# A transformer block on eight cores: reciprocal and sigmoid as exp of a negative logarithm, loads over two queues, and a new order of all steps

## Chip, cores and metric

One Trainium2 chip, all 8 cores. Each core works on one batch element of 1024 tokens x 128 features with the same program; the cores exchange nothing. The metric is the device time in microseconds of the slowest core.

## The reference, cut to what matters

```python
x = x + 0.5 * ffn(layernorm(x))          # mixture of 8 experts, top 2 of them kept
x = x + attention(layernorm(x))          # RWKV time mixing
x = x + 0.5 * ffn(layernorm(x))          # the same feed-forward weights

def ffn(x):
    scores = x @ gate_w + gate_b
    comb = scores where in the two largest of the 8, else 0
    h = relu(x @ w1[e] + b1[e])          # 128 -> 128, for each expert e
    return sum over e of comb[:, e] * (h @ w2[e] + b2[e])

def attention(x):
    x_sh = x shifted by one token
    key, value = x * tmk + x_sh * (1 - tmk), x * tmv + x_sh * (1 - tmv)
    receptance = sigmoid(x * tmr + x_sh * (1 - tmr))
    k, v, r = key @ Wk.T, value @ Wv.T, receptance @ Wr.T
    # for each token in turn
    q = maximum(u + k, w); e1 = exp(-w - q); e2 = exp(u + k - q)
    a = e1 * a + e2 * v;   b = e1 * b + e2;   wkv = a / b
    return (wkv * r) @ Wo.T + bo
```

All is float32.

## The kernel before

A core's 1024 tokens are four units of 256 tokens, a unit is two tiles of 128. There are three phases: feed-forward 0, attention, feed-forward 1. The work is cut into small steps with a name and a number, as `up.13` or `scanB.2`. One string, `ORDER`, lists all of them; each engine walks it and issues the steps that are its own, in that order. So the string fixes each engine's in-order queue; between engines only semaphores wait. Phases of different units overlap: while unit 0 is in attention, units 1 to 3 still are in feed-forward 0.

For feed-forward steps the number is `(phase * 4 + unit) * 4 + pair`, where a pair is two experts: `up.0` to `up.15` are phase 0, `up.16` to `up.31` phase 1. For the others it is the unit; a digit in the name is the phase (`yT0`, `yT1`), `L` is the normalization ahead of attention.

- `stat`, `mom` (VectorE), `rstd` (GpSimd, with `neg` and a shift where ScalarE normalizes), `norm` (VectorE or ScalarE): layer normalization.
- `yT`, `y2T` (TensorE): transposition. `hi` (ScalarE) and `lo` (VectorE) split the result into two parts, `w1hi` and `w1lo` do this for w1.
- `score`, `sc`, `best`, `comb`, `cs`, `cT`, `cC`, `bias`, `xb`: gate, top two, the experts' biases b2, added to the residual (XB).
- `up` (TensorE, six matmuls 128x256 into one of three Z banks), `relu` (ScalarE, two activations), `down` (TensorE, four float32 matmuls, eight records in the trace, into one of two O banks). Its outputs are weighted and added either by `sum` (VectorE, four instructions) or, for the eight pairs in `SCALED`, by `wa` (ScalarE, four), `fold` and `join` (GpSimd).
- `x1b` (GpSimd), `y2` (ScalarE), `diff`, `mix_k`, `mix_v`, `mix_r`, `kv` (TensorE, keys and values into bank AT), `dec` (ScalarE, four activations for e1 and e2), `scanB`, `ev`, `scanA` (VectorE), `rcp0`, `rcp1` (VectorE, reciprocals of b, half a unit each), `wkv` or `wkvP` (the product a * 1/b, on VectorE or GpSimd), `tanh`, `r` (TensorE, over AT's keys), `wkvr` (VectorE), `o` (TensorE, into bank TR), `x2` (VectorE): attention.

The sigmoid is 0.5 * (1 + tanh(x / 2)): ScalarE makes the tanh (`tanh`), and the rest is folded into the weights: `wrh` halves Wr, `rsum` (TensorE) sums its rows, `rsumC` copies that sum, and `wkvr` adds it to r before it multiplies by wkv:

```python
nc.vector.scalar_tensor_tensor(out=wkvr[:, toks(u)], in0=AT_K, scalar=r_half_sum[:, 0:1], in1=wkv[:, toks(u)],
                               op0=ALU.add, op1=ALU.mult).then_inc(wkvr_made, 1)
```

SyncE's queue loads x of unit 0, w1 in three pieces, w2, x of units 2 and 3, the attention weights; ScalarE's queue loads `pack` (b1, the gate's weights and the per-feature vectors), x of unit 1, b2. TensorE runs filler matmuls (`BUSY`) until unit 0's first normalization is done. SyncE stores each tile of the result when its last `sum` is done.

Of the kernel before, what the change touches and what calls it, by code (L numbers as in the profile page):

```python
# [7 lines left out]
P = 128  # L8
# [19 lines left out]
BUSY = {"ident": 5, "x": 0, "stats": 1, "moments": 2, "rstd": 1, "turn": 1}  # L28
# [3 lines left out]
SCALED = (((), (1,), (0, 1), (0, 1)), ((0,), (0,), (0,), ()))  # L32

NORM_ON_ACT = [('0', 1), ('0', 2), ('1', 0), ('1', 1), ('1', 2), ('L', 1), ('L', 2), ('L', 3)]

ORDER = """
zero.1 zero.0 stat0.0 mom0.0 rstd0.0 vectors.0 gatew.0 norm0.0 w1hi.0 yT0.0 w1lo.0 hi0.0 lo0.0 up.0 w1hi.1 score0.0
relu.0 w1lo.1 stat0.1 up.1 w1hi.3 mom0.1 w1hi.2 neg0.1 w1lo.3 rstd0.1 relu.1 w1lo.2 up.3 sc0.0 best0.0 up.2 comb0.0
norm0.1 stat0.2 cs0.0 down.0 stat0.3 b2hi.0 mom0.3 relu.3 mom0.2 yT0.1 rstd0.3 wrh.0 cT0.0 b2lo.0 rsum.0 down.1
hi0.1 rsumC.0 neg0.2 cC0.0 lo0.1 relu.2 rstd0.2 norm0.3 bias0.0 up.6 xb0.0 sum.0 score0.1 relu.6 up.5 norm0.2 sc0.1  # L40
down.2 sum.1 relu.5 up.7 best0.1 sum.2 down.3 relu.7 comb0.1 up.4 sum.3 cs0.1 yT0.2 relu.4 down.5 x1b.0 statL.0
hi0.2 cT0.1 momL.0 down.4 lo0.2 cC0.1 rstdL.0 wa.5 up.10 normL.0 score0.2 relu.10 fold.5 up.8 sc0.2 join.5 best0.2
y2T.0 comb0.2 relu.8 bias0.1 down.6 cs0.2 xb0.1 y2.0 sum.4 up.9 up.11 relu.9 sum.6 down.8 relu.11 diff.0 down.7
mix_k.0 wa.8 mix_v.0 yT0.3 mix_r.0 kv.0 hi0.3 sum.7 fold.8 down.9 join.8 dec.0 statL.1 x1b.1 cT0.2 down.10 momL.1
negL.1 lo0.3 rstdL.1 wa.9 scanB.0 up.13 ev.0 tanh.0 rcp1.0 down.11 fold.9 cC0.2 relu.13 rcp0.0 join.9 bias0.2 up.14
normL.1 xb0.2 r.0 relu.14 scanA.0 up.12 sum.10 score0.3 relu.12 y2T.1 up.15 sc0.3 y2.1 wkv.0 down.12 diffP.1 best0.3
wkvr.0 relu.15 comb0.3 mix_k.1 o.0 cs0.3 wa.12 mix_v.1 sum.11 kv.1 fold.12 cT0.3 x2.0 down.13 dec.1 x1b.2 statL.2
stat1.0 join.12 down.14 momL.2 mom1.0 negL.2 neg1.0 cC0.3 mix_r.1 rstd1.0 wa.13 bias0.3 scanB.1 ev.1 tanh.1 down.15
rcp1.1 fold.13 norm1.0 join.13 rcp0.1 yT1.0 r.1 hi1.0 rstdL.2 xb0.3 lo1.0 up.19 scanA.1 normL.2 sum.14 up.16 wkvP.1
relu.19 y2T.2 wkvr.1 score1.0 y2.2 sum.15 up.18 relu.16 diffP.2 o.1 relu.18 mix_v.2 up.17 mix_k.2 x2.1 x1b.3 kv.2  # L50
sc1.0 relu.17 best1.0 stat1.1 down.16 dec.2 comb1.0 mom1.1 cs1.0 statL.3 down.17 neg1.1 mix_r.2 rstd1.1 momL.3 wa.16
cT1.0 scanB.2 ev.2 norm1.1 rcp0.2 fold.16 down.18 cC1.0 join.16 negL.3 tanh.2 yT1.1 rcp1.2 bias1.0 r.2 hi1.1 rstdL.3
lo1.1 up.22 xb1.0 scanA.2 up.20 normL.3 sum.17 wkvP.2 up.21 relu.20 wkvr.2 y2T.3 score1.1 sum.18 y2.3 down.20
relu.21 diffP.3 sc1.1 relu.22 o.2 mix_k.3 best1.1 down.19 mix_v.3 comb1.1 x2.2 kv.3 cs1.1 wa.20 mix_r.3 stat1.2
cT1.1 up.23 dec.3 mom1.2 fold.20 sum.19 down.21 join.20 neg1.2 store.0 cC1.1 scanB.3 rstd1.2 tanh.3 bias1.1 down.22
relu.23 xb1.1 ev.3 sum.21 norm1.2 r.3 yT1.2 rcp1.3 down.23 hi1.2 lo1.2 up.24 sum.22 up.25 relu.24 rcp0.3 score1.2
relu.25 down.24 scanA.3 sc1.2 wkvP.3 up.27 best1.2 comb1.2 up.26 wkvr.3 cs1.2 wa.24 sum.23 o.3 cT1.2 relu.26 fold.24
x2.3 store.1 down.25 cC1.2 stat1.3 relu.27 join.24 mom1.3 bias1.2 down.26 rstd1.3 xb1.2 sum.25 norm1.3 sum.26 yT1.3
down.27 hi1.3 lo1.3 score1.3 up.28 sc1.3 best1.3 up.29 comb1.3 relu.28 sum.27 cs1.3 up.30 relu.29 cT1.3 down.28
store.2 cC1.3 relu.30 bias1.3 down.29 xb1.3 sum.28 up.31 relu.31 sum.29 down.30 sum.30 down.31 sum.31 store.3  # L60
# [10 lines left out]
def macaron_kernel(nc, x, packed, w1, w2, b2, att_w, out):  # L71
# [13 lines left out]
    def scaled(j):  # L85

        f, u, p = split(j)
        return p in SCALED[f][u]

    def summed(f, u):  # L90

        return [j for j in range((f * UNITS + u) * PAIRS, (f * UNITS + u + 1) * PAIRS) if not scaled(j)]
# [13 lines left out]
    def halves_inverted(u):  # L106
        return max(nth_of(("rcp0", "rcp1"), f"rcp{k}", u) for k in range(TILES))

# [4 lines left out]
        "AT": {"rsum": "rsumC", "kv": "ev", "r": "wkvr"},  # L113
# [10 lines left out]
    with ExitStack() as ctx:  # L124
# [26 lines left out]
        minus_half = sb("minus_half", [P, TILES])  # L151
        table_in = sb("table_in", [P, 1])
# [35 lines left out]
        r_half_w = sb("r_half_w", [P, P])  # L188
        r_ones = sb("r_ones", [P, 1])
        r_half_sum = sb("r_half_sum", [P, 1])  # L190
# [5 lines left out]
        B_ = sb("B_", [P, T])  # L196
        rcp = sb("rcp", [P, T])
# [12 lines left out]
        w2_in = sem("w2_in")  # L210
# [4 lines left out]
        zeroed = sem("zeroed")  # L215
        ident_made = sem("ident_made")
# [16 lines left out]
        rstd_made = {k: sem(f"rstd_made_{k}") for k in LN}  # L233
        neg_made = {k: sem(f"neg_made_{k}") for k in LN}
# [32 lines left out]
        r_half_made = sem("r_half_made")  # L267
        r_ones_set = sem("r_ones_set")
        r_sum_full = sem("r_sum_full")
        r_sum_made = sem("r_sum_made")  # L270
# [9 lines left out]
        b_made = sem("b_made")  # L280
        rcp_made = sem("rcp_made")
# [36 lines left out]
        def sums(j):  # L318

            f = split(j)[0]  # L320
            mine = [i for s, i in order if s == "sum" and split(i)[0] == f]
            return PAIR * TILES * mine.index(j)

        def o_emptied(j):
            if scaled(j):
                return scaled_made, nth("wa", j)
            return sum_step[split(j)[0]], sums(j) + PAIR * TILES

        def ffn_made(f, u):

            return sum_step[f], sums(summed(f, u)[-1]) + PAIR * TILES

        EMPTIED_BY = {"y2": yT_made, "x2": x2_made, "rsumC": r_sum_made, "ev": ev_made, "wkvr": wkvr_made}
# [14 lines left out]

        def normed(k, u):
            return (normed_act[k] if (k, u) in NORM_ON_ACT else normed_dve[k]), norm_count(k, u)  # L350
# [10 lines left out]
        def load(queue, u):  # L361
            queue.dma_start(X0[:, here(u)], x_t[:, here(u)]).then_inc(x_in[u], 16)
# [4 lines left out]
        def _(sp):  # L367
            load(sp, 0)
            for lo, hi in ((0, 1), (1, 2), (2, 4)):
                part = slice(lo * PAIR, hi * PAIR)  # L370
                started = sp.dma_start(w1_f[:, part], w1[:, part])
                started.then_inc(w1_in[lo], 16)
            sp.dma_start(w2_f[:], w2).then_inc(w2_in, 16)
            load(sp, 2)
            load(sp, 3)
            sp.dma_start(att_T[:], att_w).then_inc(att_in, 16)
# [11 lines left out]
        def _(pool):  # L388
            nc.gpsimd.memset(table_in[:], 0.0)
            nc.gpsimd.memset(minus_half[:], -0.5)  # L390
            nc.gpsimd.memset(r_ones[:], 1.0).then_inc(r_ones_set, 1)
# [80 lines left out]

        @block.scalar
        def _(act):
            act.wait_ge(zeroed, 1)
            nc.scalar.activation(table_out[:], table_in[:], ACT.Exp)
            act.dma_start(pack[:], packed).then_inc(pack_in, 16)
            load(act, 1)
# [472 lines left out]
```

## Time and profile before

| what | value |
|---|---|
| median of 3 runs | 93.75 us (92.93 to 96.1) |
| the profiled execution's own time | 93.16 us |
| its span, slowest core (core 5) | 91.3 us |
| spans of the other cores | 88.6 to 90.7 us |
| busy in core 5's span: TensorE, VectorE, ScalarE, GpSimd | 79.6, 74.6, 56.5, 38.4 us |

The profile shows one execution; busy time is the time in which an engine has at least one instruction under way. PE is TensorE's matmul, PEld its weight load, DVE VectorE, ACT ScalarE, POOL GpSimd, SP SyncE. Matmuls overlap in their records, so TensorE's busy time is an upper bound of its work. PEclk is the granted clock as a share of 2.4 GHz.

### The profile page before, as it was taken

Reading aid. Unit: us, or ns where it says so; the run is one execution under the profiler, and the core shown is the slowest. Engines: PE = TensorE matmul, PEld = TensorE weight load, DVE = VectorE, ACT = ScalarE, POOL = GpSimd, SP = SyncE. Lnnn points to the kernel's source line nnn. Section 1 sums busy time; section 2 is a strip of 40 time slices with the busy share of each in tenths; the row PEclk is TensorE's granted clock in tenths of the full one; section 3 lists DMA queues with packets and bytes.
Section 4 is the critical chain, followed back from the end, with each engine's and each line's share of the span. In section 5 each row is a group of like instructions: output and inputs, shape, how many; then the busy total and the mean of one; then the engine's idle time right before and its main releaser. Section 6 shows DMA issues by size and latency. Waiting matters only on the chain.

```text
span 91.3 us, 2024 instructions; the slowest of 8 cores (88.6 to 91.3 us)
## 1 busy us (share of the span) xinstructions
PE 79.6 (87%) x582; PEld 73.7 (81%) x582; DVE 74.6 (82%) x296; ACT 56.5 (62%) x159; POOL 38.4 (42%) x90
## 2 busy tenths in 40 slices
PE   2958999999999999998799896999989976699840
PEld 2947999999999998997568786899869966599640
DVE  0366482999589999999999899999999997965991
ACT  6013693676876699789829789397954491146300
POOL 6520437002770497058885358842830365010000
PEclk9997557999999999999999999999999999999996
DMA  1778600000000000000000000000000010002001
GB/s 37 121 205 270 228 0 0 0 4 7 0 0 4 0 7 4 0 0 0 4 0 7 0 0 0 0 0 0 29 29 0 7 36 29 0 0 65 0 0 57
DMA packets 3179, 2.62 MB, mean 29 GB/s; under 512 B 304, under 2 KB 2784, under 8 KB 3168
## 3 DMA queue, kind: packets, MB, share of 16 engines
q1 hardware_dynamic: 2688, 2.23, 7.9%
q10 hardware_dynamic: 480, 0.26, 1.9%
q8 instruction: 5, 0.08, 0.4%
q14 instruction: 6, 0.05, 0.2%
HBM read 1.96 MB, written 0.52 MB: 27 GB/s over the span
## 4 chain that ended last, share of the span: by engine, by line
DVE 30%; PE 29%; issue 15%; POOL 13%; ACT 5%; DMA 5%; DVEq 0%; POOLq 0%
DVE OUT L702 13%; PE O L879 9%; DMA pack<-packed 5%; PE Z L853 5%; PE Z L857 4%; PE Z L854 4%; POOL XA L445 3%; POOL fold L431 3%; PE TR L818 2%; POOL rstd_L L410 2%; DVE X L702 2%; DVE comb L666 2%; DVE XB L677 2%; POOL X1B L450 1%; ACT y_hi L519 1%
## 5 line engine op out<-in xcount | busy, mean ns | idle before, releaser
L879 PE MATMUL O<-w_f,H 128*128 128x128 f32 x252 | 34.3, 282 | 2.7 <-ACT S L496 1.5
L879 PEld LDWEIGHTS O<-w_f,H 128*128 128x128 f32 x252 | 31.3, 195 | 4.4 <-issue 4.3
L534 ACT ACTIVATE H<-Z,pack 128x256 f32<-128x256 f32 x64 | 26.4, 477 | 11.7 <-PE Z L857 11.7
L853 PE MATMUL Z<-y_hi,w_hi 128*128 128x256 f32 x64 | 20.8, 325 | 0.3 <-ACT y_hi L519 0.2
L857 PE MATMUL Z<-y_lo,w_hi 128*128 128x256 f32 x64 | 19.4, 303 | 0.0
L854 PE MATMUL Z<-y_hi,w_lo 128*128 128x256 f32 x64 | 18.8, 294 | 0.0
L853 PEld LDWEIGHTS Z<-y_hi,w_hi 128*128 128x128 f32 x64 | 13.1, 204 | 1.1 <-ACT y_hi L519 1.1
L857 PEld LDWEIGHTS Z<-y_lo,w_hi 128*128 128x128 f32 x64 | 13.1, 204 | 0.6 <-DVE y_lo L631 0.5
L854 PEld LDWEIGHTS Z<-y_hi,w_lo 128*128 128x128 f32 x64 | 13.1, 205 | 0.0
L702 DVE SCALAR_TENSOR_TENSOR OUT<-O,comb,OUT 128x128 f32<-128x128 f32 x42 | 12.6, 344 | 0.6
L702 DVE SCALAR_TENSOR_TENSOR X<-O,comb,X 128x128 f32<-128x128 f32 x36 | 10.2, 342 | 0.2
L496 ACT ACTIVATE S<-O,comb 128x128 f32<-128x128 f32 x32 | 9.1, 373 | 1.9 <-DVE comb L666 1.8
L423 POOL CAST comb_split<-comb 128x32 fp32r<-128x32 f32 x8 | 1.8, 226 | 16.6 <-DVE comb L666 16.6
L431 POOL TENSOR_TENSOR fold<-S 128x256 f32<-128x256 f32 x8 | 6.0, 750 | 5.7 <-ACT S L496 5.5
L519 ACT ACTIVATE y_hi<-TR 128x256 fp32r<-128x256 f32 x8 | 3.1, 384 | 7.0 <-PE TR L818 7.0
L750 DVE RECIPROCAL rcp<-B_ 128x128 f32<-128x128 f32 x8 | 7.2, 928 | 0.0
L410 POOL TENSOR_TENSOR rstd<-var_eps,minus_half 128x2 f32<-128x2 f32 x8 | 6.2, 774 | 0.7
L818 PE MATMUL TR<-ident,Y 128*128 128x128 f32 x16 | 3.3, 286 | 3.0 <-DVE Y L623 2.4
L800 PE MATMUL O<-ident 128*128 128x128 f32 x20 | 4.3, 382 | 1.7 <-POOL ident L394 1.6
L598 DVE BATCH_NORM_STATS2 st<-X 128x6 f32<-128x128 f32 x16 | 3.7, 280 | 2.2 <-DMA X<-x 2.2
L800 PEld LDWEIGHTS O<-ident 128*128 128x128 f32 x20 | 3.9, 287 | 1.9 <-POOL ident L394 1.6
L818 PEld LDWEIGHTS TR<-ident,Y 128*128 128x128 f32 x16 | 1.8, 140 | 4.0 <-DVE Y L623 2.8
(100 smaller groups left out, 141.7 us busy)
## 6 DMA issues: line engine op xcount, KB each, us to landing
w_f<-w SPq DMA_DIRECT2D x1, 512.0 KB, 7.4
out<-OUT SPq DMA_DIRECT2D x8, 64.0 KB, 1.6
X<-x SPq DMA_DIRECT2D x3, 128.0 KB, 7.2
w_f<-w SPq DMA_DIRECT2D x2, 128.0 KB, 4.8
w_f<-w SPq DMA_DIRECT2D x1, 256.0 KB, 6.6
att_T<-att_w SPq DMA_DIRECT2D x1, 256.0 KB, 6.9
X<-x ACTq DMA_DIRECT2D x1, 128.0 KB, 5.1
pack<-packed ACTq DMA_DIRECT2D x1, 78.5 KB, 4.3
```

The lines of the kernel that those rows point to most:

```text
L410: nc.gpsimd.tensor_tensor(rstd[k][:, here(u)], var_eps[k][:, here(u)], minus_half[:], ALU.pow).then_inc(rstd_made[k], 1)
L431: nc.gpsimd.tensor_tensor(fold[:, n % S_RING], S[:, n % S_RING, 0:UNIT], S[:, n % S_RING, UNIT:2 * UNIT], ALU.add).then_inc(fold_made, 1)
L496: last = nc.scalar.activation(S[:, n % S_RING, at:at + P], o_bank(j)[:, at:at + P], ACT.Copy, scale=comb[f][:, u * TILES + c, e:e + 1])
L534: last = nc.scalar.activation(h_slot(j)[:, toks(k)], z_bank(j)[:, toks(k)], ACT.Relu, bias=b1_col[:, e:e + 1])
L702: nc.vector.scalar_tensor_tensor(out=dst[:, t], in0=out_bank(j, c)[:, k * UNIT + c * P:k * UNIT + (c + 1) * P], scalar=comb[f][:, t, e:e + ...
L750: nc.vector.reciprocal(rcp[:, n], B_[:, n]).then_inc(rcp_made, 1)
L800: nc.tensor.matmul(O[0][:, 0:P], ident[:], ident[:], start=True, stop=True)
L818: last = nc.tensor.transpose(TR[:, c * P:(c + 1) * P], Y[k][:, n], ident[:])
L853: nc.tensor.matmul(z, w1_hi[:, e], y_hi[f][:, toks(u)], start=True, stop=False)
L854: nc.tensor.matmul(z, w1_lo[:, e], y_hi[f][:, toks(u)], start=False, stop=False)
L857: last = nc.tensor.matmul(z, w1_hi[:, e], y_lo[f][:, toks(u)], start=False, stop=True)
L879: last = nc.tensor.matmul(out_bank(j, c)[:, at:at + P], h_slot(j)[:, at:at + P], w2_f[:, PAIR * p + k], start=True, stop=True)
```

## The change

- ScalarE makes 1/b as exp(-log b): steps `lnB` and `rcp`, a whole unit each. VectorE's `rcp0` and `rcp1` are gone.
- ScalarE makes the sigmoid as exp(-log(1 + exp(-x))): steps `sgE`, `sgL`, `sgX`. `tanh`, `wrh`, `rsum` and `rsumC` are gone, and `wkvr` is a plain product.
- The loads are spread otherwise over SyncE's and ScalarE's queues, w2 in two pieces.
- `ORDER` is new for all engines.
- TensorE waits for the free bank before it waits for the input. `SCALED` lists experts instead of pairs, the same ones (16 of 64 expert-and-unit cases, always both of a pair). `FILL` (filler matmuls) and `RSTD_ON_ACT` (inverse deviation on ScalarE) are new and empty.

```diff
+FILL = {}
+SYNC_LOADS = ('x.0', 'w1.11', 'w1.23', 'w2.01', 'w2.23', 'x.3', 'att')
+ACT_LOADS = ('w1.00', 'pack', 'x.1', 'x.2', 'b2')
-SCALED = (((), (1,), (0, 1), (0, 1)), ((0,), (0,), (0,), ()))
+SCALED = (((), (2, 3), (0, 1, 2, 3), (0, 1, 2, 3)), ((0, 1), (0, 1), (0, 1), ()))
+RSTD_ON_ACT = []
 ORDER = """
-zero.1 zero.0 stat0.0 mom0.0 rstd0.0 vectors.0 gatew.0 norm0.0 w1hi.0 yT0.0 w1lo.0 hi0.0 lo0.0 up.0 w1hi.1 score0.0
-relu.0 w1lo.1 stat0.1 up.1 w1hi.3 mom0.1 w1hi.2 neg0.1 w1lo.3 rstd0.1 relu.1 w1lo.2 up.3 sc0.0 best0.0 up.2 comb0.0
...
-y2T.0 comb0.2 relu.8 bias0.1 down.6 cs0.2 xb0.1 y2.0 sum.4 up.9 up.11 relu.9 sum.6 down.8 relu.11 diff.0 down.7
-mix_k.0 wa.8 mix_v.0 yT0.3 mix_r.0 kv.0 hi0.3 sum.7 fold.8 down.9 join.8 dec.0 statL.1 x1b.1 cT0.2 down.10 momL.1
-negL.1 lo0.3 rstdL.1 wa.9 scanB.0 up.13 ev.0 tanh.0 rcp1.0 down.11 fold.9 cC0.2 relu.13 rcp0.0 join.9 bias0.2 up.14
-normL.1 xb0.2 r.0 relu.14 scanA.0 up.12 sum.10 score0.3 relu.12 y2T.1 up.15 sc0.3 y2.1 wkv.0 down.12 diffP.1 best0.3
...
-x2.3 store.1 down.25 cC1.2 stat1.3 relu.27 join.24 mom1.3 bias1.2 down.26 rstd1.3 xb1.2 sum.25 norm1.3 sum.26 yT1.3
-down.27 hi1.3 lo1.3 score1.3 up.28 sc1.3 best1.3 up.29 comb1.3 relu.28 sum.27 cs1.3 up.30 relu.29 cT1.3 down.28
-store.2 cC1.3 relu.30 bias1.3 down.29 xb1.3 sum.28 up.31 relu.31 sum.29 down.30 sum.30 down.31 sum.31 store.3
+zero.0 zero.1 stat0.0 mom0.0 rstd0.0 w1hi.0 norm0.0 vectors.0 yT0.0 gatew.0 w1lo.0 hi0.0 lo0.0 w1hi.1 up.0 w1lo.1
+score0.0 stat0.1 relu.0 up.1 mom0.1 sc0.0 rstd0.1 w1hi.2 best0.0 w1hi.3 w1lo.2 relu.1 comb0.0 up.2 neg0.1 w1lo.3
...
+lo0.3 cT0.1 down.4 cC0.1 join.5 wa.8 bias0.1 cs0.2 up.11 xb0.1 fold.8 sum.4 down.6 relu.11 join.8 y2T.0 up.12 sum.6
+y2.0 down.9 relu.12 diff.0 mix_k.0 down.7 wa.9 mix_v.0 mix_r.0 kv.0 sum.7 sgE.0 fold.9 sgL.0 score0.3 dec.0 up.13
+x1b.1 statL.1 sc0.3 join.9 up.15 best0.3 comb0.3 relu.13 cT0.2 momL.1 down.12 negL.1 rstdL.1 scanB.0 relu.15 down.10
+ev.0 cC0.2 wa.12 scanA.0 cs0.3 bias0.2 up.14 xb0.2 normL.1 fold.12 sum.10 down.11 sgX.0 join.12 lnB.0 r.0 relu.14
+sum.11 y2T.1 down.13 rcp.0 y2.1 wkv.0 down.15 diffP.1 wkvr.0 wa.13 mix_v.1 o.0 mix_k.1 fold.13 x2.0 kv.1 stat1.0
...
+stat1.3 cs1.2 mom1.3 sum.23 rstd1.3 cT1.2 up.26 wa.24 store.1 down.25 norm1.3 cC1.2 relu.26 fold.24 yT1.3 bias1.2
+hi1.3 down.26 join.24 lo1.3 xb1.2 up.30 sum.25 score1.3 relu.30 up.28 sc1.3 best1.3 up.29 relu.28 comb1.3 sum.26
+cs1.3 down.27 relu.29 cT1.3 down.28 sum.27 cC1.3 bias1.3 xb1.3 store.2 down.29 sum.28 up.31 sum.29 down.30 relu.31
+sum.30 down.31 sum.31 store.3
 """
...
         def _(act):
+            load(act, ACT_LOADS[0])
             act.wait_ge(zeroed, 1)
             nc.scalar.activation(table_out[:], table_in[:], ACT.Exp)
-            act.dma_start(pack[:], packed).then_inc(pack_in, 16)
-            load(act, 1)
-            act.wait_ge(b2_zeroed, 1)
-            act.dma_start(b2_f[0:SPLITS * TILES * E], b2).then_inc(b2_in, 16)
+            for what in ACT_LOADS[1:]:
+                load(act, what)
...
-            def receptance(u):
+            def sigmoid_exp(u):
                 act.wait_ge(mix_made["r"], nth("mix_r", u))
-                nc.scalar.activation(rec[:, toks(u)], mixed_in["r"][:, toks(u)], ACT.Tanh, scale=0.5).then_inc(rec_made, 1)
+                nc.scalar.activation(rec_log[:, toks(u)], mixed_in["r"][:, toks(u)], ACT.Exp, scale=-1.0).then_inc(rec_exp_made, 1)
+
+            def sigmoid_log(u):
+                if u == 0:
+                    act.wait_ge(columns_set, 2)
+                act.wait_ge(rec_exp_made, nth("sgE", u))
+                nc.scalar.activation(rec_log[:, toks(u)], rec_log[:, toks(u)], ACT.Ln, bias=one_col[:, 0:1]).then_inc(rec_log_made, 1)
+
+            def sigmoid(u):
+                act.wait_ge(rec_log_made, nth("sgL", u))
+                nc.scalar.activation(rec[:, toks(u)], rec_log[:, toks(u)], ACT.Exp, scale=-1.0).then_inc(rec_made, 1)
+
+            def denominator_log(u):
+
+                act.wait_ge(b_made, nth("scanB", u))
+                nc.scalar.activation(log_b[:, toks(u)], B_[:, toks(u)], ACT.Ln).then_inc(log_b_made, 1)
+
+            def reciprocal(u):
+                act.wait_ge(log_b_made, nth("lnB", u))
+                nc.scalar.activation(rcp[:, toks(u)], log_b[:, toks(u)], ACT.Exp, scale=-1.0).then_inc(rcp_made, 1)
...
-                nc.vector.scalar_tensor_tensor(out=wkvr[:, toks(u)], in0=AT_K, scalar=r_half_sum[:, 0:1], in1=wkv[:, toks(u)],
-                                               op0=ALU.add, op1=ALU.mult).then_inc(wkvr_made, 1)
+                nc.vector.tensor_tensor(wkvr[:, toks(u)], AT_K, wkv[:, toks(u)], ALU.mult).then_inc(wkvr_made, 1)
...
             def down(j):
                 f, u, p = split(j)
-                pe.wait_ge(w2_in, 16)
+                output_bank_free(j)
+                fill("down", j, o_bank(j))
+                pe.wait_ge(w2_in[piece("w2", p)], 16)
                 pe.wait_ge(relu_made, nth("relu", j))
-                output_bank_free(j)
```

In ScalarE's new order the steps of the attention stand in this sequence, with the others between them: `sgE.0 sgL.0 dec.0 sgX.0 lnB.0 rcp.0 dec.1 sgE.1 sgL.1 lnB.1 rcp.1 sgX.1 sgE.2 sgL.2 dec.2 sgX.2 lnB.2 rcp.2 sgE.3 sgL.3 sgX.3 dec.3 lnB.3 rcp.3`.

## Rows read from the trace of the kernel before

**Rows 1.** The table of cores: span and mean granted clock of TensorE.
```profile
core 1: 88.7 us, clock 1.000
core 5: 91.3 us, clock 0.955
```

**Rows 2.** Busy time by stretch, core 5: length, PE, PEld, DVE, ACT, POOL busy, PEclk, DMA share, GB/s.
```profile
6.50:15.60 9.10, 8.81 (x46) 8.46 (x46) 5.24 (x28) 4.89 (x14) 3.59 (x9) 0.62 0.41 131
15.60:30.70 15.10, 15.04 (x129) 14.74 (x129) 13.19 (x57) 11.24 (x33) 4.18 (x11) 1.00 0.01 2
30.70:78.35 47.65, 42.68 (x323) 38.51 (x320) 45.70 (x166) 34.69 (x101) 26.82 (x51) 1.00 0.03 7
78.35:91.30 12.95, 9.13 (x72) 8.41 (x72) 8.61 (x34) 3.74 (x10) 0.44 (x2) 0.95 0.07 22
```

**Rows 3.** The same for core 1, cut at the same steps.
```profile
28.20:75.70 47.50, 42.49 (x320) 38.35 (x318) 45.55 (x165) 34.52 (x101) 26.84 (x51) 1.00 0.03 7
```

**Rows 4.** Groups by line and shape, core 5: busy us, mean ns, idle before.
```profile
L750 DVE RECIPROCAL rcp<-B_ 128x128 f32<-128x128 f32 x8 | 7.2, 928 | 0.0
L766 DVE SCALAR_TENSOR_TENSOR wkvr<-AT,r_half_sum,wkv 128x256 f32<-128x256 f32 x4 | 1.9, 476 | 0.0
L772 DVE TENSOR_TENSOR X<-TR,X1B 128x256 f32<-128x256 f32 x4 | 1.7, 414 | 0.0
L543 ACT ACTIVATE mixed_r<-mixed_r 128x256 f32<-128x256 f32 x4 | 1.7, 428 | 0.0
L554 ACT ACTIVATE e<-e 128x256 f32<-128x256 f32 x4 | 1.7, 415 | 0.0
L556 ACT ACTIVATE e<-e,neg_2w 128x256 f32<-128x256 f32 x4 | 2.0, 503 | 0.0
L539 ACT ACTIVATE yT<-TR 128x256 f32<-128x256 f32 x4 | 1.5, 382 | 0.0
L702 DVE SCALAR_TENSOR_TENSOR OUT<-O,comb,OUT 128x128 f32<-128x128 f32 x42 | 12.6, 344 | 0.6
L496 ACT ACTIVATE S<-O,comb 128x128 f32<-128x128 f32 x32 | 9.1, 373 | 1.9 <-DVE comb L666 1.8
L534 ACT ACTIVATE H<-Z,pack 128x256 f32<-128x256 f32 x64 | 26.4, 477 | 11.7 <-PE Z L857 11.7
L476 ACT ACT_TABLE_LOAD x1 | 1.3, 1283 | 0.7 <-PEq L943 0.7
```

**Rows 5.** TensorE on core 1 in order of time: start, us, instruction, idle before.
```profile
9.84 0.36 PE L853 MATMUL Z<-y_hi,w_hi 128*128 128x256 f32 x1 [0.64 <-DVE w_lo L576]
...
11.34 1.05 PE L879 MATMUL O<-w_f,H 128*128 128x128 f32 x8
12.23 0.38 PE L818 MATMUL TR<-ident,Y 128*128 128x128 f32 x2
```

**Rows 6.** The start on core 5 in order of time.
```profile
1.06 0.42 ACTq L477 DMA_DIRECT2D pack<-packed  x1
4.33 0.72 POOL L410 TENSOR_TENSOR rstd<-var_eps,minus_half 128x2 f32<-128x2 f32 x1
5.39 0.16 DVE L580 TENSOR_TENSOR u_minus_w<-pack 128x1 f32<-128x1 f32 x1 [1.45 <-DMA pack<-packed]
5.88 0.60 DVE L623 TENSOR_SCALAR Y<-X,mv,rstd 128x128 f32<-128x128 f32 x2
```

**Rows 7.** The page's DMA line: tenths busy in 40 slices of 2.28 us.
```profile
DMA  1778600000000000000000000000000010002001
```

**Rows 8.** The chain that ended last, its last pieces and `yT1.3`.
```profile
78.35 0.44 PE TR L818 x2
...
88.98 0.35 DVE OUT L702
```

**Rows 9.** The longest waits of TensorE in the middle, core 5: total us, times, longest.
```profile
PE TR L818 <- DVE Y L623: 2.4, 2, 1.5
PE O L879 <- ACT S L496: 1.5, 3, 0.9
```

## What it will do: the prediction, made before the kernel was run

> **What bounds the kernel now.** I read first the table of cores [rows 1]: core 1 takes 88.7 us at the full granted clock, the slowest, core 5, takes 91.3 us at a mean granted clock of 0.955. All sums below are for core 5, whose span stands 1.86 us under its execution's 93.16 us; the median of the three runs is 93.75 us, 0.59 us above that execution.
>
> Second, the busy time by stretch [rows 2]. I cut where the work changes: 6.5 us (first transposition of unit 0), 30.7 us (TensorE's `kv.0` starts at 30.88), 78.35 us (`yT1.3`, the last transposition), end. From 6.5 to 30.7 TensorE has work nearly without a gap (8.81 of 9.10 us, 15.04 of 15.10 us): that stretch is TensorE's. In the 47.65 us of the middle, where four units go through attention while feed-forward work fills in, VectorE is busy 45.70 us, 96%; TensorE shows 42.68 us and ScalarE 34.69 us. So VectorE bounds the middle. In the last 12.95 us TensorE shows 9.13 and VectorE 8.61 us: a short chain of both.
>
> Third, the same table for core 1 [rows 3]: its middle is 47.50 us, the same, but it gets there 2.5 us earlier. Core 5 lost this at the start: 0.8 us before its first transposition, and the rest between 6.5 and 15.6 us, where the granted clock was 0.62 (about half of those 9.1 us at 1.2 instead of 2.4 GHz). I keep that loss in the forecast, as the change leaves the filler matmuls of `BUSY` alone.
>
> **Part 1: reciprocals off VectorE.** Eight reciprocals at 0.928 us, together 7.2 us, all in the middle, disappear from VectorE [rows 4]. `wkvr` becomes a plain product of the same size as `x2`: 4 x (0.476 - 0.414) = 0.25 us less. `wrh` and `rsumC` (0.35 us) and the two matmuls of `rsum` (0.3 us) leave the first stretch.
>
> **Part 2: what ScalarE takes.** Per unit, tanh (0.428 us) goes; two exps without a bias vector, one log with one, then a log and an exp come. The traced exp of the decays costs 0.415 us without and 0.503 us with a bias vector [rows 4]. No log is in the trace; I take an exp of the same shape, and as bounds the cheapest and dearest activation on 256 columns, 0.382 us (`y2`) and 0.503 us. So 4 x (4 x 0.415 + 0.503) = 8.65 us, less 1.7 us: +6.95 us, bounds +5.9 and +8.4 us. All of it lies in the middle, where ScalarE has 13 us free [rows 2].
>
> **Part 3: the moved steps.** Counting steps in the two orders: one `up` and one `down` more stand before `kv.0`; the middle loses two `down`, one `up`, one `relu`, one `hi`, one `lo`, one `wa`, one bias matmul, one `xb` and two `sum`; the end, from `yT1.3` on, gains one `down`, one bias matmul, one `xb`, one join and two `sum`. Prices: on core 1 two ups follow each other from 9.84 us on, a down starts at 11.34 and the step after it at 12.23 [rows 5]: 0.75 us for an up, 0.89 us for a down. A sum is 4 x 0.30 = 1.2 us, `wa` 4 x 0.284 = 1.14 us, a relu 2 x 0.41 = 0.82 us, `lo`, `xb` and `hi` about 0.4 us each [rows 4].
>
> The middle then has: VectorE 45.70 - 7.2 - 0.25 - 2.4 - 0.8 = 35.0 us; ScalarE 34.69 + 6.95 - 0.82 - 0.38 - 1.14 = 39.3 us; TensorE 42.68 - 1.78 - 0.75 - 0.1 = 40.1 us. TensorE and ScalarE are now level, and both above VectorE. If the fullest engine is used as well as VectorE was (96%), the middle takes 40.1 / 0.96 = 41.8 us. If TensorE keeps every gap it has now (47.65 - 42.68 = 4.97 us), it takes 45.1 us. Two queues that are level and hand work to each other will not reach the first, and part of the gaps, those that end on VectorE's `sum`, `stat` and `Y`, should shrink; I take the middle between the ends, 43.4 us: **-4.25 us**.
>
> First stretch: TensorE is full, so the moved up and down are on the path, +1.6 us; `rsum` gone, -0.3 us.
>
> **Part 4: the loads and the new start.** On core 5 unit 0's normalization waited for `pack`: the inverse deviation was done at 5.05 us, and `Y` began at 5.88, behind `vectors` and `gatew` [rows 6]. The new order puts `norm0.0` ahead of them, so up to 0.8 us comes back there. On core 1 there was no such wait, but TensorE stood 0.64 us for the low part of w1 [rows 5]; w1's second pair now is second on SyncE's queue instead of third. Against it: `pack` is issued one DMA issue later on ScalarE's queue (0.42 us [rows 6]), and w1's first pair now starts together with unit 0's x rather than behind it. While the weights load, the core's DMA engines are 6 to 8 tenths busy in the slices from 2.3 to 11.4 us [rows 7], so the loads wait for bytes more than for issues. The start gives between -0.8 and +0.4 us; I take -0.5 us, nearer to the gain because the wait on `pack` is in the rows of the very core that ends last. Splitting w2 adds one issue of 0.43 us on SyncE's idle queue: nothing. The waits that TensorE makes in another order (the bank before its input) are the same waits at the head of the same queue: nothing, as `FILL` and `RSTD_ON_ACT` are empty.
> The Trainium skill, "Trainium Kernel Development and Optimization", section Key Constraints, says that the queues of the several engines share the same 16 DMA engines and that a second queue only saves issue time. By that rule the loads would give nothing and only the moved `norm0.0` counts, which leaves the start at between -0.8 and 0 us on core 5.
> So first stretch and start: 1.6 - 0.3 - 0.5 = **+0.8 us**.
>
> **The end.** One down and one bias matmul more, +1.0 us for TensorE. VectorE gets two sums and an `xb` more: 8.61 + 2.8 = 11.4 us; with 0.8 us from `yT1.3` until its first `lo` (the transposition 0.44, `hi` 0.38) and 2.0 us from the last sum's end (89.33) to the span's end [rows 8] that is 14.2 us against 12.95. So **+1.2 us**, bounds +0.9 and +1.5.
>
> **Sum.** 0.8 - 4.25 + 1.2 = -2.25 us: 93.16 becomes 90.9 us, and on the median 93.75 becomes **91.5 us**.
>
> **Rivals.**
> *TensorE's gaps stay.* Its longest waits in the middle end on ScalarE's scaled outputs (1.5 us in three) and on `Y` (one of 1.5 us) [rows 9], and the change speeds neither: `wa` now stands in a fuller queue. Then the middle is 45.1 us: -2.55 + 2.0 = -0.55, 93.2 us. For it: on core 1 the longest gaps are just these. Against it: ScalarE's wait ahead of those is for `comb` of VectorE, which is relieved.
> *ScalarE becomes the bound, the slower case.* Its queue is in order. `lnB.u` waits at its head for `scanB.u`, `sgX` and `rcp` for the step before; behind them stand relus (`relu.14` behind `lnB.0`), and with three Z banks a late relu stops `up`. ScalarE idles 12.96 us of the middle now, mostly for TensorE. It decides from 6.35 us of idle time that is latency and stays: 39.3 + 6.35 + 2.0 = 47.65, the break-even. If all 12.96 stays, the middle is 52.3 us, +4.6 + 2.0: 100.3 us. I price the case half way between, 9.7 us of idle time: +3.3 us, 97.1 us. Against it: most of this idle time is the wait of H for Z (11.7 us over the span [rows 4]), that is, ScalarE being ahead, which extra work fills.
> *The tables are switched.* If exp and log can't stand in one loaded table, ScalarE's order has seven groups of logs among the exps, so 14 loads at 1.283 us [rows 4], 18.0 us: ScalarE's middle is at least 57.3 us, +9.65 + 2.0 = 105.4 us. The trace of before has one load and only exp, tanh and simple functions, so it can't show this.
> The Trainium skill, "ScalarE: Activation LUTs", section Table sets, says that one shipped set holds both exp and log, so that a kernel needing both has one load; by that rule the switched case doesn't occur. It also puts a switch with its drain at 2.66 us, by which 14 would be an estimated 37 us.
> *The floor is reached.* Middle 41.8 us, the start at its better bound: -5.85 + 1.6 = -4.25, 89.5 us.
>
> **Chances.** Forecast (90.3 to 92.7 us) 0.51; TensorE's gaps stay 0.25; floor 0.10; ScalarE the bound 0.10; tables switched 0.04. About 2% (1.9 us) is what a measurement of this kernel can tell from no change. Faster by over 2% is under 91.87 us: 0.42 of the forecast, all of the floor, 0.02 of the first rival: 0.54. Slower: 0.14 from the two rivals and 0.01: 0.15. Same: 0.31. The range runs from the floor with a better end (89.0) to the first rival with the worse bounds of start and end (-2.55 + 1.75 + 1.4 = +0.6, 94.4 us), rounded to 94.5. Another draw of which core meets a low clock moves either end by about 1 us: core 5 ends 2.6 us after core 1.
>
> **What the changed profile would show.** One table load; VectorE near 35 us and ScalarE near 39 us busy between `kv.0` and `yT1.3`, this stretch at 42 to 45 us; log activations at about 0.415 us; the wait for `pack` gone ahead of `Y`; a longer end, with VectorE nearly full. I am wrong if the middle isn't shorter though VectorE is emptier: then TensorE's wait for S or Z's relu, or ScalarE's wait for `B_`, must have grown; or if the start loses what the middle gains.

## The result: 114.45 us, 22% slower

The changed kernel takes 114.45 us, median of 4 runs (113.81 to 115.73), against 94.31 us of the kernel before (92.93 to 96.1, 4 runs): ratio 1.224, 95% interval 1.202 to 1.246. The forecast was 91.5 us, the range ended at 94.5 us. The case that came is the one I gave 0.04: ScalarE's tables are switched. (ScalarE takes a function from a table that has to be loaded; a load is an instruction on its queue.) Ratios and their intervals leave out executions, some per cent longer, in which one die shows a lower granted clock than the other, while medians are over all. Each ratio is taken to executions of the kernel before from the same session.

The table of cores after, where [rows 1] had 88.7 and 91.3 us:
```profile
core 1: 109.9 us, clock 0.922
core 5: 111.9 us, clock 0.934
```
Core 5 by stretch, cut at the same steps as [rows 2] (columns as there):
```profile
6.80:33.80 27.00, 25.79 (x188) 25.00 (x187) 19.89 (x91) 18.13 (x52) 8.94 (x21) 1.00 0.14 48
33.80:98.00 64.20, 46.38 (x298) 42.53 (x297) 39.56 (x150) 56.73 (x125) 23.60 (x48) 0.89 0.02 5
98.00:111.90 13.90, 10.12 (x82) 9.39 (x80) 10.11 (x39) 3.93 (x10) 1.16 (x3) 0.96 0.07 19
```
The middle is 64.2 us instead of 47.65 us. VectorE is down from 45.7 to 39.6 us there; ScalarE is up from 34.7 to 56.7 us, and TensorE's mean granted clock is 0.89. Groups by line of the page, core 5, answering to [rows 4]:
```profile
L602 ACT ACT_TABLE_LOAD x4 | 5.1, 1283 | 0.1
L615 ACT ACT_TABLE_LOAD x4 | 5.1, 1283 | 0.1
L611 ACT ACT_TABLE_LOAD x3 | 3.8, 1283 | 0.1
L641 ACT ACT_TABLE_LOAD x2 | 2.6, 1283 | 0.0
L602 ACT ACTIVATE rec_log<-rec_log,one_col 128x256 f32<-128x256 f32 x4 | 2.0, 511 | 0.0
L839 DVE TENSOR_TENSOR wkvr<-AT,wkv 128x256 f32<-128x256 f32 x4 | 1.7, 423 | 4.3 <-POOL wkv L521 2.2 <-PE AT L980 2.1
```
Thirteen loads stand here; the fourteenth is at L606, and one more, as before, is at the start (L530). ScalarE in order of time shows them in pairs, one ahead of a group of logs and one ahead of the next exp:
```profile
34.19 0.43 ACT L596 ACTIVATE rec_log<-mixed_r 128x256 f32<-128x256 f32 x1
34.70 1.28 ACT L602 ACT_TABLE_LOAD   x1
35.99 0.51 ACT L602 ACTIVATE rec_log<-rec_log,one_col 128x256 f32<-128x256 f32 x1
...
37.25 1.28 ACT L641 ACT_TABLE_LOAD   x1
38.55 0.42 ACT L641 ACTIVATE e<-e 128x256 f32<-128x256 f32 x1
...
43.12 1.28 ACT L611 ACT_TABLE_LOAD   x1
44.41 0.42 ACT L611 ACTIVATE log_b<-B_ 128x256 f32<-128x256 f32 x1
```
The first exp of this stretch ends at 34.62 us and the log begins at 35.99 us: 1.37 us for a switch. The log itself costs 0.42 us, or 0.51 us with a bias vector. What the fuller ScalarE does to the others, in the table of waits (engine, line, releaser: total us, times, longest):
```profile
DVE y_lo L720 <- ACT y_hi L571: 7.2, 4, 4.6
PE O L961 <- ACT H L586: 5.9, 2, 3.0
PE SM L946 <- ACT combT L577: 5.3, 3, 2.5
```
`y_hi`, `H` and `combT` are short ScalarE steps (`hi`, `relu`, `cC`) that stand in its in-order queue behind the loads and the attention steps; in [rows 9] no wait of TensorE for them was among the longest.

For all that follows I cut each core at three of TensorE's steps: start to `yT0`, the first stretch to `kv.0`, the middle to `yT1.3`, the end. The table gives for each stretch what the cores show that lose the least clock in it. The middles of the second, third and fourth kernel hold some us at half clock, 1.2 GHz, on every core:

| kernel | to `yT0` | first stretch | middle | end |
|---|---|---|---|---|
| before | 5.7 to 6.2 | 22.5 | 47.6 | 12.8 |
| after | 6.5 to 7.8 | 24.4 | 64.2 | 13.8 |
| one table | 6.5 to 7.5, one core 10.1 | 24.4 | 46.8 | 13.8 |
| one table, old loads | 5.7 to 6.1 | 24.0 to 24.9 | 45.5 | 13.8 |
| the same, two ScalarE steps moved, gaps filled (last version) | 5.6 to 6.0 | 24.1 to 24.9 | 44.4 | 13.8 |

### The profile page after: what moved, and what is told of

Its sections match the earlier page's. It is cut to its first block, busy times and chain, and to the rows that moved or that the text cites. A ratio compares the mean times of both kernels' runs of the same rounds, so it can differ in the third digit from the quotient of the medians.

```text
span 111.9 us, 2042 instructions; the slowest of 8 cores (109.4 to 111.9 us)
## 1 busy us (share of the span) xinstructions
PE 86.9 (78%) x580; PEld 81.0 (72%) x580; DVE 71.0 (63%) x286; ACT 80.7 (72%) x189; POOL 37.1 (33%) x91
## 4 chain that ended last, share of the span: by engine, by line
ACT 29%; PE 26%; DVE 22%; issue 13%; DMA 6%; POOL 1%; ACTq 0%; DVEq 0%; POOLq 0%
DVE OUT L792 10%; PE O L961 10%; DMA pack<-packed 6%; PE Z L934 4%; DVE X L792 4%; ACT S L548 4%; ACT H L586 4%; PE Z L938 3%; PE Z L935 3%; ACT L615 3%; ACT L602 2%; ACT L611 2%; ACT rec_log L602 2%; PE TR L896 2%; ACT Y L564 1%
## 5 line engine op out<-in xcount | busy, mean ns | idle before, releaser
L961 PE MATMUL O<-w_f,H 128*128 128x128 f32 x252 | 37.3, 300 | 7.0 <-ACT H L586 5.9
L961 PEld LDWEIGHTS O<-w_f,H 128*128 128x128 f32 x252 | 34.2, 212 | 8.7 <-issue 6.1
L935 PE MATMUL Z<-y_hi,w_lo 128*128 128x256 f32 x64 | 19.8, 309 | 0.0
L934 PEld LDWEIGHTS Z<-y_hi,w_hi 128*128 128x128 f32 x64 | 13.9, 217 | 3.3 <-issue 2.3
L938 PEld LDWEIGHTS Z<-y_lo,w_hi 128*128 128x128 f32 x64 | 13.9, 217 | 0.2
L935 PEld LDWEIGHTS Z<-y_hi,w_lo 128*128 128x128 f32 x64 | 14.0, 218 | 0.0
L720 DVE TENSOR_TENSOR y_lo<-TR,y_hi 128x256 fp32r<-128x256 f32 x8 | 3.4, 419 | 7.3 <-ACT y_hi L571 7.2
L873 PE MATMUL O<-ident 128*128 128x128 f32 x20 | 5.3, 444 | 2.2 <-POOL ident L439 1.6
L946 PE MATMUL SM<-b_split,combT 128*128 128x256 f32 x8 | 2.9, 364 | 5.3 <-ACT combT L577 5.3
L521 POOL TENSOR_TENSOR wkv<-A_,rcp 128x256 f32<-128x256 f32 x3 | 2.2, 728 | 11.5 <-ACT rcp L615 11.5
```

Of the source, the lines that this page charges most:

```text
L873: nc.tensor.matmul(bank[:, 0:P], ident[:], ident[:], start=True, stop=True)
L934: nc.tensor.matmul(z, w1_hi[:, e], y_hi[f][:, toks(u)], start=True, stop=False)
L935: nc.tensor.matmul(z, w1_lo[:, e], y_hi[f][:, toks(u)], start=False, stop=False)
L938: last = nc.tensor.matmul(z, w1_hi[:, e], y_lo[f][:, toks(u)], start=False, stop=True)
L961: last = nc.tensor.matmul(out_bank(j, c)[:, at:at + P], h_slot(j)[:, at:at + P], w2_f[:, PAIR * p + k], start=True, stop=True)
```

## Experiments

**One table, and the parts apart.** The edit of the first is one line ahead of the first exp:
```diff
+            nc.scalar.preload_act_table_set("natural_log_exp_and_others")
             nc.scalar.activation(table_out[:], table_in[:], ACT.Exp)
```


> The changed kernel with one table that holds both exp and log, loaded by hand at the start; nothing else differs. Theory T (the table loads are the loss): ScalarE loses 14 x 1.28 = 18 us of loads, and the time comes to what was forecast without switches, 90 to 94 us. Rival S (ScalarE's in-order queue with the added steps is the bound, with or without loads): only part comes back, 97 to 105 us. Rival O (the new order itself is bad): over 100 us.

96.96 us, 1.028 (1.017 to 1.039). One load is left, and nothing else differs. So the switches cost 17.5 of the 20.1 us, 1.25 us each, lost clock included; the rest of the change, without them, is still slower. Core 1, the middle (31.60) and the end:
```profile
31.60:78.40 46.80, 43.00 (x299) 39.49 (x299) 38.67 (x150) 38.24 (x112) 24.61 (x49) 0.93 0.03 7
78.40:92.20 13.80, 10.05 (x82) 9.32 (x80) 10.11 (x39) 3.91 (x10) 1.16 (x3) 0.95 0.07 19
```

The lower clock of this middle, 0.93, is part of its 46.8 us. From 48 to 52 us the clock is 0.50 on core 1; on core 7 it is 0.71 and then 0.50, and the middle is 45.5 us.

The second has the arithmetic of before, in the new order and with the new loads:
```diff
-... sum.7 sgE.0 fold.9 sgL.0 score0.3 ... sgX.0 join.12 lnB.0 ... down.13 rcp.0 ...
+... sum.7 tanh.0 fold.9 score0.3 ... join.12 ... down.13 rcp1.0 rcp0.0 ...
```


> The kernel before with the new order and the new loads, but its own arithmetic: tanh on ScalarE, reciprocals on VectorE (the two halves where the new order has rcp). One table set. Theory T: the order was made for other queues, VectorE keeps 7.2 us that the order doesn't plan for, so 93 to 97 us, near the kernel before. Rival O: over 100 us.

101.05 us, 1.074 (1.064 to 1.083); middle 50.3 to 51.7 us, 2.7 us and more above before. The new order is bad for the old arithmetic.

The third has the new arithmetic, in one table, in the order and with the loads of before. Each step stands in the place of the one that it replaces:
```diff
-ev.1 tanh.1 down.15 rcp1.1 fold.13 norm1.0 join.13 rcp0.1
+ev.1 sgE.1 sgL.1 sgX.1 down.15 lnB.1 fold.13 norm1.0 join.13 rcp.1
```


> The kernel before in its own order and with its own loads, with the new arithmetic (sgE, sgL, sgX where tanh stood, lnB and rcp where the two reciprocals stood) and one table that holds exp and log. Theory T: VectorE loses 7.2 us of work in the stretch that it bounds, ScalarE takes 7 us into its idle time: 90 to 94 us. Rival S: ScalarE's fuller queue costs more than VectorE gains, 96 us or more.

99.28 us beside 93.98 us by the medians. The one execution that enters a ratio took 97.14 us, against 93.78 us some 3.6% more. The middle is 50.7 us on the two cores at full clock and up to 52.0 us on the others; on those two cores the end is as before, 13.0 us, and the first stretch 22.3 and 23.5 us. The new order with the old arithmetic and the new arithmetic in the old order are each slower than both together.

The fourth has the first's one table and the loads of before:
```diff
-SYNC_LOADS = ('x.0', 'w1.11', 'w1.23', 'w2.01', 'w2.23', 'x.3', 'att')
-ACT_LOADS = ('w1.00', 'pack', 'x.1', 'x.2', 'b2')
+SYNC_LOADS = ('x.0', 'w1.00', 'w1.11', 'w1.23', 'w2.03', 'x.2', 'x.3', 'att')
+ACT_LOADS = ('pack', 'x.1', 'b2')
```


> The changed kernel with one hand-loaded table, and the loads as before. Set against the run with one table and the new loads it gives the worth of the new loads alone: by the forecast's step between 0.8 us slower and 0.4 us faster than that run; by the profile after, where the first inverse deviation came later than before, up to 1 us faster.

96.31 us, 1.024 (1.017 to 1.031). The start is that of before again (`yT0` at 5.7 to 6.1 us), the middle 45.5 us on six cores and 46.7 and 47.1 us on the two that lose more clock in it. So of the 1.3 us between this middle and the 46.8 us of the first experiment at least a part is clock; why the half clock lasts longer there is not shown.

**Loads put into the kernel before.** A load by hand ahead of `tanh` and behind it (shown), and likewise around the second half of `dec` for three units, 14 in all:
```diff
+                nc.scalar.preload_act_table_set("exp_and_others")
                 nc.scalar.activation(rec[:, toks(u)], mixed_in["r"][:, toks(u)], ACT.Tanh, scale=0.5).then_inc(rec_made, 1)
+                nc.scalar.preload_act_table_set("exp_and_others")
```


> The kernel before, unchanged but for 14 further loads of its own table on ScalarE: around each of the four tanh, and around the second half of dec for units 0 to 2. 14 x 1.28 = 18 us on ScalarE, which has 13 us free in the middle. If a load costs the path its full time, +14 to +18 us, 108 to 112 us; if half hides in ScalarE's idle time, +5 to +9 us, 99 to 103 us; if they hide, 94 to 96 us.

118.79 us, 1.271 (1.267 to 1.275): 25.3 us for 14 loads, 1.8 us each and more than the 18 us that the loads last. The middle is 68.7 to 71.5 us at the same arithmetic; the mean granted clock falls to between 0.85 and 0.91. A group of them:
```profile
L544 ACT ACT_TABLE_LOAD x4 | 5.1, 1283 | 0.1
```

**The new loads alone.** The kernel before with the two new lists:
```diff
+SYNC_LOADS = ('x.0', 'w1.11', 'w1.23', 'w2.01', 'w2.23', 'x.3', 'att')
+ACT_LOADS = ('w1.00', 'pack', 'x.1', 'x.2', 'b2')
```


> The kernel before with only the loads changed (w1's first pair first on ScalarE's queue, pack behind it, w2 in two). By the forecast's step 0.8 us faster to 0.4 us slower; by the profiles after, where unit 0's x landed 1 to 4 us later, 1 to 2 us slower: 95 to 96 us.

95.33 us, 1.021 (1.016 to 1.025). Middle and end are unchanged, and the first stretch is on most cores (22.4 to 22.9 us, 23.6 and 24.0 us on two); `stat0.0` begins at 3.8 to 6.7 us instead of 3.0. VectorE's wait on core 3 for unit 0's x:
```profile
DVE st L614 <- DMA X<-x: 5.8, 1, 5.8
```
On the same core before it was 2.2 us. x is still first on SyncE's queue and is issued at 0.73 us as before; only now the 128 KB of w1's first pair start on the other queue in the same moment. That these delay x fits the rows; no run moves them alone.

**Which engine bounds the middle.** Four runs take work off one engine or two in the old order and put nothing in its place. The reciprocals left out, a multiplied by b:
```diff
-                nc.vector.tensor_tensor(wkv[:, toks(u)], A_[:, toks(u)], rcp[:, toks(u)], ALU.mult).then_inc(wkv_made, 1)
+                nc.vector.tensor_tensor(wkv[:, toks(u)], A_[:, toks(u)], B_[:, toks(u)], ALU.mult).then_inc(wkv_made, 1)
```


> The kernel before with the eight reciprocals left out (a is multiplied by b instead of by 1/b) and nothing put in their place, in the old order: VectorE loses 7.2 us of the middle, ScalarE gets nothing. Theory V (VectorE bounds the middle, as the forecast said): the middle falls from 47.6 us by 4 us or more, 89 to 90 us. Rival P (the middle is bound by TensorE and by waits that another order doesn't change; what the new order saved there was only the work it moved): the middle stays above 45.5 us, 92 us or more.

92.51 us, 0.995 (0.987 to 1.003). One matmul term of `up` left out:
```diff
-                    nc.tensor.matmul(z, w1_lo[:, e], y_hi[f][:, toks(u)], start=False, stop=False)
```


> The kernel before with the term of w1's low part left out: each up has four matmuls in place of six, 64 matmuls fewer, 32 of them in the middle (3.8 us), 24 before it (2.8 us), 8 after it (0.9 us). If TensorE's work bounds the middle, it falls from 47.6 by 3.5 us or more. If the chain of waits bounds it, it falls by less than 1.5 us, and only the first stretch gets shorter by its 2.8 us.

93.73 us, 0.996 (0.990 to 1.003). I had expected the first stretch to get shorter by the 2.8 us of the 24 matmuls left out there. It did not. Core 1 of before, and core 5 of this run:
```profile
5.70:28.20 22.50, 21.75 (x175) 20.68 (x175) 18.80 (x86) 16.59 (x47) 7.76 (x19) 1.00 0.18 58
5.80:28.20 22.40, 19.42 (x150) 17.58 (x151) 19.17 (x86) 16.61 (x47) 7.92 (x19) 1.00 0.17 56
```
Both edits together:


> As the run with less TensorE work, and without the eight reciprocals. If in that run VectorE took over as the bound, the middle now falls by a further 2 us or more, to 42 us; if a chain of waits bounds both, by less than 1 us.

92.90 us, 0.988 (0.980 to 0.997). And ScalarE relieved, `dec` made of two exps straight from `AT_K`, the two relus ahead of them left out (e2 shown, e1 likewise):
```diff
-                nc.scalar.activation(e2[:, n], AT_K, ACT.Relu, bias=w_minus_u[:, 0:1], scale=-1.0).then_inc(under_made, 1)
-                nc.scalar.activation(e2[:, n], e2[:, n], ACT.Exp, scale=-1.0).then_inc(e2_made, 1)
+                nc.scalar.activation(e2[:, n], AT_K, ACT.Exp, bias=w_minus_u[:, 0:1], scale=-1.0).then_inc(e2_made, 1)
```


> The kernel before with dec cut to two activations (the two exps straight from PSUM; the two relus, and with them the maximum of the reference, are left out): ScalarE loses 4 x 0.75 = 3 us in the middle, where it was busy 34.7 of 47.6 us. If ScalarE's work stands on the chain of waits, the middle falls by 1.5 to 3 us; if ScalarE's idle time is real slack, by less than 0.5 us, as with VectorE.

93.43 us beside 93.49 us by the medians: no difference to be seen. The middle of the four, one row of each kernel's table by stretch. Without reciprocals, core 5:
```profile
28.40:75.50 47.10, 42.60 (x322) 38.49 (x321) 39.45 (x158) 34.61 (x101) 26.77 (x51) 1.00 0.03 7
```
Without the term of `up`, core 5:
```profile
28.30:75.70 47.40, 40.34 (x290) 35.07 (x289) 45.45 (x166) 34.28 (x100) 27.00 (x51) 1.00 0.02 7
```
Without both, core 0:
```profile
28.30:74.90 46.60, 40.10 (x289) 35.03 (x288) 39.04 (x157) 34.23 (x100) 26.98 (x51) 1.00 0.02 7
```
With the short `dec`, core 3:
```profile
28.30:75.90 47.60, 42.87 (x321) 38.58 (x320) 45.54 (x165) 32.12 (x93) 27.30 (x51) 1.00 0.02 7
```
VectorE 6.2 us emptier gives 0.5 us; TensorE 2.2 us emptier (by busy time; by count 32 matmuls, which follow each other at 0.12 us) gives 0.2 us; both give 1.0 us; ScalarE 2.4 us emptier gives nothing. With VectorE relieved, TensorE still has this wait, for the same step. TensorE in order of time on core 1 of before:
```profile
52.93 1.13 PE L879 MATMUL O<-w_f,H 128*128 128x128 f32 x8 [0.86 <-ACT S L496]
```
and on core 5 without reciprocals, 0.12 us later:
```profile
53.05 1.13 PE L881 MATMUL O<-w_f,H 128*128 128x128 f32 x8 [0.86 <-ACT S L498]
```

**What ScalarE's additions cost in the old order.** Only the sigmoid, the reciprocals left on VectorE:
```diff
-ev.1 tanh.1 down.15 rcp1.1 fold.13
+ev.1 sgE.1 sgL.1 sgX.1 down.15 rcp1.1 fold.13
```


> Old order and old loads, reciprocals on VectorE as before, only the sigmoid as exp, log, exp, with one table. ScalarE gets 3.6 us more in the middle. If the added ScalarE work in the old order is what made the arithmetic alone slower, this gives about half of its loss: 95 to 97 us. If only lnB and rcp (which wait for a scan at the head of ScalarE's queue) cost, 93 to 94.5 us.

95.99 us, 1.036 (1.018 to 1.053); middle 49.5 us, +1.9. Only the reciprocals, one exp standing in for the sigmoid:
```diff
-ev.1 tanh.1 down.15 rcp1.1 fold.13 norm1.0 join.13 rcp0.1
+ev.1 sgX.1 down.15 lnB.1 fold.13 norm1.0 join.13 rcp.1
```


> Old order and old loads, lnB and rcp on ScalarE where the two reciprocals stood, one table; the sigmoid is left out (one exp in the place of the tanh). If the head-of-queue wait of lnB for scanB costs more than VectorE's 7.2 us bring: 96 to 98 us. If the added work alone counts: 93 to 95 us.

96.53 us, 1.034 (0.995 to 1.074), too wide to tell by the time; the middle is 47.8 to 48.0 us, +0.3. Together (the third experiment) they cost +3.1 us and more, though VectorE has lost its reciprocals there.

**Moving a few steps of the kernel before.** `norm0.0` ahead of `vectors.0` (shown), and `w1hi.3` and `w1lo.3` earlier:
```diff
-rstd0.0 vectors.0 gatew.0 norm0.0 w1hi.0
+rstd0.0 norm0.0 vectors.0 gatew.0 w1hi.0
```


> The kernel before with three steps moved at the start: norm0.0 ahead of vectors and gatew, w1hi.3 ahead of relu.0, w1lo.3 ahead of stat0.1. TensorE's wait of 0.6 to 0.8 us for the low part of w1 goes, and the wait for pack on the cores where it is late: 0.5 to 1 us faster, 92.7 to 93.2 us. If w1's last piece lands too late, relu.0 waits for it and nothing is won, or 0.5 us lost.

93.37 us, 1.004 (0.996 to 1.012), every stretch as before. `wa.16` ahead of `dec.2` and `down.16` ahead of `kv.2`:
```diff
-x1b.3 kv.2 sc1.0 relu.17 best1.0 stat1.1 down.16 dec.2
+x1b.3 down.16 kv.2 sc1.0 relu.17 best1.0 stat1.1 wa.16 dec.2
```


> The kernel before with down.16 ahead of kv.2 on TensorE and wa.16 ahead of dec.2 on ScalarE, so that down.18 needn't wait 0.86 us for ScalarE's scaled outputs. Won there: up to 0.9 us, 92.7 us. If dec.2, now 1 us later, is the chain that matters, nothing, or 0.5 us slower.

97.21 us. None of its six executions enters a ratio, so I go by the cores: on those at full clock the middle is 48.7 us, 1.1 us longer, and 50.2 us where clock is lost too. `norm1.3` ahead of `sum.25`:
```diff
-xb1.2 sum.25 norm1.3 sum.26 yT1.3
+xb1.2 norm1.3 sum.25 sum.26 yT1.3
```


> The kernel before with norm1.3 ahead of sum.25 on VectorE, so that the last transposition doesn't wait behind four sums. TensorE's wait of 1.47 us there shrinks by 0.5 us: 93.0 us. If the sums put off stop the O banks as long, no change.

94.27 us, 1.005 (1.001 to 1.009): middle -0.7 us, end +1.2 us. None of the three moves won anything.

**The clock in the new middle.** All cores of the fourth experiment lose the clock once. TensorE on core 3:
```profile
43.65 0.35 PE L946 MATMUL SM<-b_split,combT 128*128 128x256 f32 x1 [1.19 <-ACT combT L577]
44.41 0.41 PE L896 MATMUL TR<-ident,Y 128*128 128x128 f32 x2 [0.41 <-ACT Y L564]
45.38 0.36 PE L934 MATMUL Z<-y_hi,w_hi 128*128 128x256 f32 x1 [0.56 <-ACT y_hi L571]
```
and its table by stretch, at half the clock (1.2 GHz) from 48 to 50 us though never idle:
```profile
46.00:48.00 2.00, 2.00 (x13) 2.00 (x14) 1.90 (x8) 1.97 (x7) 0.73 (x1) 0.71 0.03 8
48.00:50.00 2.00, 2.00 (x11) 2.00 (x11) 1.68 (x14) 0.91 (x3) 1.67 (x4) 0.50 0.00 0
```
The three waits, 2.16 us together, end on `combT`, `Y` and `y_hi`, which stand in ScalarE's queue among `dec.1`, the sigmoid and the norms. I put filler matmuls on the identity into them, with the loads and the table of the fourth experiment:
```diff
-FILL = {}
+FILL = {"bias0.3": 11, "yT1.0": 3, "up.16": 4}
```


> The changed kernel with one table and the old loads, plus 18 filler matmuls where TensorE waits for ScalarE between kv.1 and up.16 (11 ahead of bias0.3, 3 ahead of yT1.0, 4 ahead of up.16). Theory C (that wait lets the clock fall to half for some 3 us in every core): the clock stays at 1.0, the middle loses 1 to 1.5 us, 95 us. Rival: the fillers only delay, same or 0.3 us slower than without them.

94.70 us, 1.012 (1.007 to 1.017): middle 45.1 to 45.4 us in every core. `cC0.3` ahead of `dec.1`, `sgL.1` behind `hi1.0`, and `FILL = {"yT1.0": 13, "up.16": 5}`:


> As the run with fillers, and on ScalarE cC0.3 ahead of dec.1 and hi1.0 ahead of sgL.1; fillers 13 ahead of yT1.0 and 5 ahead of up.16. By theory S (ScalarE's burst of attention steps stands ahead of what TensorE waits for) a further 0.5 to 1 us off the middle, 94 us. If ScalarE's order doesn't matter there, the same as the run with fillers alone.

94.24 us, 1.005 (1.002 to 1.009); middle 45.0 us. The 13 fillers ran on past the moment when `Y` was ready, so the last version has `{"yT1.0": 7, "up.16": 2}`:


> As the run with fillers and reordered ScalarE steps, with 7 and 2 fillers in place of 13 and 5: a filler is two records of 0.11 us, so 13 ran 2.9 us from 42.24 on core 1 and held yT1.0 from 44.2 to 45.14. The middle should fall from 45.0 to 43.8 us with the clock still at 1.0, the time to 93 us, below the kernel before. If 7 are too few and the clock falls again, the middle is 45 us or more in some cores.

93.92 us, 1.003 (1.000 to 1.007); middle 44.4 us in all cores, full clock in it. TensorE on core 4 in order of time, the fillers and what is left of the wait:
```profile
42.10 1.72 PE L874 MATMUL TR<-ident 128*128 128x128 f32 x14
44.12 0.44 PE L897 MATMUL TR<-ident,Y 128*128 128x128 f32 x2 [0.29 <-ACT Y L565]
```
and its table by stretch:
```profile
5.90:30.10 24.20, 22.82 (x187) 21.76 (x187) 20.02 (x91) 18.23 (x53) 9.03 (x21) 1.00 0.16 53
30.10:74.50 44.40, 42.27 (x316) 38.49 (x315) 38.47 (x150) 37.87 (x111) 24.58 (x48) 1.00 0.03 8
```
On this core 5.9 + 24.2 + 44.4 + 13.8 = 88.3 us, against 88.6 us for the best core of before: the same time. The middle gained 3.2 us, and the first stretch and the end gave back 2.7 us. No version beat the kernel before. The gain isn't the clock's alone: with fillers only the clock was kept too, and the middle was 45.1 to 45.4 us.

## Why the prediction was wrong, step by step

*The tables.* This is the step that failed. The forecast took log and exp to stand in one loaded table and put the switches at nothing; 14 switches came and cost 17.5 us. The mechanism and the count (14 loads at 1.283 us, seven groups of logs) were those of my rival; 0.04 was far too little for an operation that no row of before showed. Before had one load, with exp and tanh only. The Trainium skill, "ScalarE: Activation LUTs", section Table sets, says that one set holds exp and log, and I concluded that the switched case doesn't occur. The trace disagrees with the conclusion: one set does serve both, as the first experiment shows with its single load, but the kernel as written has a load ahead of each group of logs and another ahead of the next exp. The 37 us that I estimated from that page's price of a switch (section What ACT_TABLE_LOAD costs) are above what 14 switches cost here, 17.5 and 25.3 us, and the trace has 1.37 us from one activation to the next. My own price for the case, 105.4 us on the median, was 9.0 us under the 114.45 us. Of that 6.9 us are the middle, where I took the floor, a ScalarE that is never idle, for the price: the stretch is 64.2 us at 56.7 us of ScalarE work, against my 57.3 us. The other 2 us are the start and the first stretch.

*"VectorE bounds the middle."* This step failed too, apart from the tables: with them out of the way the change is 2.4 to 2.8% slower, not 2.4% faster. VectorE was 96% busy, as the row [rows 2] says, but that does not say what stands behind it. Relieving it gave 0.5 us, relieving TensorE 0.2 us, both 1.0 us. With both relieved 46.6 us are left, at 39.0 us of VectorE and 40.1 us of TensorE; which chain of work and waits sets them I haven't shown. ScalarE's work in `dec` isn't on it, as 2.4 us less of it gave nothing; its queue may have a part in it, as additions to it cost 1.9 and 3.1 us.

*The middle, -4.25 us.* Measured once tables and loads are out: -2.1 us; -2.2 to -2.5 us where fillers keep the clock; and -3.2 us in the last version, with two ScalarE steps moved and fewer fillers. Against 43.4 us that is 45.5, 45.1 to 45.4 and 44.4 us, and only the last lies inside my two ends (41.8 and 45.1 us). The terms: ScalarE 38.2 us (39.3 forecast) and the log at 0.42 and 0.51 us held; VectorE came to 38.7 us, not 35.0. Some 1 us of that is that in the middle only 5 instructions of `sum` fewer are on it (44 against 49) where I took two whole sums, 8, off; 0.75 us is three scans of `A_` at 0.96 us each instead of 0.71 us; and 1.0 us is that I took 7.2 us off for reciprocals whose records overlap their neighbours: without them it is 6.2 us emptier. What the gain of 2.1 us comes from is not shown. The moved matmul work, -2.6 us by my prices, has about the size, but in the old order 2.2 us less of TensorE's work gave 0.2 us, and the reciprocals' 7.2 us gave 0.5 us.

*The ends.* +0.8 us forecast for the start with the first stretch, of which 1.3 us in the first stretch; measured +1.6 to +1.9 us there on the cores at full clock. TensorE has 22.8 us of work instead of 21.75 us, and its gaps grew from 0.75 to 1.4 us, with short waits for X, S, Y and `y_hi` beside the one for `w_lo`. But the reason that I gave, that TensorE is full there and so the moved `up` and `down` are on the path, failed: with 2.3 us less TensorE work in it the stretch of before is still 22.4 us. What lengthens it in the new order is not shown. The end, +1.2 us, came to +1.0 us: right in size.

*The loads, -0.5 us.* Wrong in sign and outside its bound of +0.4 us: unit 0's x comes 0.8 to 3.7 us later, and the kernel is 2.1% slower when only the loads are changed. I named the term (w1's first pair starts together with x) and under-priced it. The Trainium skill, "Trainium Kernel Development and Optimization", section Key Constraints, says that the queues share the DMA engines and interleave; the later x agrees with that in kind. That by this rule the loads would give nothing, as I wrote, is not what came: they cost. Moving `norm0.0` up gave nothing.

*"ScalarE the bound"* as a rival had a real part: in the old order its additions cost 3.1 us and more, though it was idle for 13 us of that stretch.

*My test of error* ("the middle isn't shorter though VectorE is emptier: then TensorE's wait for S or Z's relu must have grown") named the right kind of sign, waits of TensorE for ScalarE, and for S and Z's relu. In the changed kernel those for `H` (the relu) and `combT` are the longest, in the version with one table and the old loads those for `combT`, `Y` and `y_hi`.

*Slips of reading and of sums.* A granted clock of 0.62 over 9.1 us is about three quarters of them at 1.2 GHz, not half; I kept the measured loss, so no sum depends on it. The floor's stretches add up to 1.7 us, not 1.6 (89.6 us), and its better end to 89.3 us, not 89.0.

**Still open:** which chain of steps sets 46.6 us with both engines relieved; why the first stretch is 1.6 to 1.9 us longer in the new order; and whether w1's first pair alone delays x.

## What to carry to other kernels

A function that the kernel hasn't used yet needs its table counted before anything else is: if the trace of before can't show it, look in the new trace for loads in pairs, and load the table that holds both by hand. An engine at 96%, or one without gaps, need not be what a stretch waits for; before work is moved off it, take that work out altogether and see what is left: here 0.5 us of 7.2 us. In an order laid out by hand, time won in one stretch can be lost in its neighbours, so sum all stretches.

## What the hardware showed beyond the forecast

The granted clock doesn't show all of TensorE's slow stretches. Core 1 of the last version has a granted clock of 1.000 and still spends 27.5 us in the first stretch: its matmuls of 256 columns follow each other at 0.21 us until 13.4 us, at 0.12 us on core 4. TensorE in order of time on core 1:
```profile
8.60 0.55 PE L935 MATMUL Z<-y_hi,w_hi 128*128 128x256 f32 x1 [1.58 <-DVE w_lo L666]
...
9.16 0.42 PE L939 MATMUL Z<-y_lo,w_hi 128*128 128x256 f32 x1
9.38 0.41 PE L935 MATMUL Z<-y_hi,w_hi 128*128 128x256 f32 x1
```
and on core 4:
```profile
7.52 0.28 PE L935 MATMUL Z<-y_hi,w_hi 128*128 128x256 f32 x1
7.64 0.29 PE L936 MATMUL Z<-y_hi,w_lo 128*128 128x256 f32 x1
```
This costs some 3 us and decides which core ends last: core 5 after (27.0 us in its first stretch), core 1 here. A wait of 1.58 us for the low part of w1 stands ahead of these rows, but it isn't what began the slow rate: the transposition ahead of that wait was slow already, 0.69 us against 0.44 us on core 4.
```profile
5.90 0.69 PE L897 MATMUL TR<-ident,Y 128*128 128x128 f32 x2
```
Core 1 of before shows such a transposition too, at 5.69 us, and from 7.66 us on its matmuls follow each other at 0.12 us. What ends the slow rate early there and late here is open.
